# A sort by one-hot products: the comparison's column numbers in PSUM, and another order of the stages in a round

## The edit

The column numbers 0 to 48 are copied once, as 32-bit floats, to the last 49 columns of the PSUM bank that holds the prefix sums (these use its first 392 columns). `both_hot` in the sort reads them there, and no longer from the 16-bit table in SBUF. On VectorE `hot` moves from the third place of the round to the second, behind `bump`. On TensorE `prefix` moves from the first place to the third, behind `same` and `late`, and waits until the comparison of the following step is done, so that it doesn't write the bank while VectorE reads the numbers there.

```diff
-def both_hot(kn, e, out, i):
+def both_hot(kn, e, out, i, numbers=None):
+    numbers = kn.iotah[:, 0:NB] if numbers is None else numbers
     return e.tensor_tensor(out, kn.khh[:, :, bass.ds(i * GT, GT)].unsqueeze(3).to_broadcast([P, 2, GT, NB]),
-                           kn.iotah[:, None, None, 0:NB].to_broadcast([P, 2, GT, NB]), ALU.is_equal)
+                           numbers[:, None, None, :].to_broadcast([P, 2, GT, NB]), ALU.is_equal)
...
     def build(r):
+        numbers = r["prefix"][:, BANK - NB:BANK]
...
             e.tensor_copy(r["upto"][:, 3, GT - 1, :], kn.start[:, 1, :]).then_inc(r["bumped"], 1)
+            ch(e.tensor_copy(numbers, kn.iota[:, 0:NB]))
+            ch.wait()
...
-                both_hot(kn, e, r["ohhi"][:, st.quad, :, :, :], st.i).then_inc(r["hot"], 1)
+                both_hot(kn, e, r["ohhi"][:, st.quad, :, :, :], st.i, numbers).then_inc(r["hot"], 1)
...
-            run_steps(e, ch, [(bump, 2), (place, 3), (hot, 0), (finish, 3)], n, 4)
+            run_steps(e, ch, [(bump, 2), (hot, 0), (place, 3), (finish, 3)], n, 4)
...
             def prefix(st):
-                wait_step(e, r["hot"], st)
+                e.wait_ge(r["hot"], min(st.i + 2, n) if isinstance(st.i, int) else st.i + 2)
...
-            run_steps(e, ch, [(prefix, 1), (same, 1), (late, 3), (rank, 2), (drank, 2), (early, 2)], n, 4)
+            run_steps(e, ch, [(same, 1), (late, 3), (prefix, 1), (rank, 2), (drank, 2), (early, 2)], n, 4)
```

## The program it belongs to

```python
edge_index = jnp.stack([src, dst])
h = jnp.maximum(_layernorm(x, axis=-1), 0.0)
x = x + _L0_gnn_ref(h, edge_index, ...)       # attention over edges, sums by node
h = jnp.maximum(_layernorm(x, axis=-1), 0.0)
x = x + _L1_gnn_ref(h, edge_attr_64, ..., src, dst)   # segment_sum(g * xj_all[dst], src)
h = jnp.maximum(_layernorm(x, axis=-1), 0.0)
x = x + _L2_gnn_ref(h, edge_index, edge_weight, ...)
h = jnp.maximum(_layernorm(x, axis=-1), 0.0)
x = x + _L3_gnn_ref(h, edge_index, edge_attr_3, edge_attr_50, ...)  # segment_sum(W * x[dst], src)
```

## Baseline

| what | value |
|---|---|
| time, median of 3 runs | 8463.91 us (8461.17 to 8478.46) |
| profiled execution | 8405.21 us, its span 8403.5 us |
| TensorE matmul busy | 4811.4 us (57%) |
| VectorE busy | 4551.1 us (54%) |
| GpSimd busy | 4259.2 us (51%) |
| ScalarE busy | 2642.8 us (31%) |
| mean granted TensorE clock | 0.695 of full speed |

### Profiler output for the unedited kernel

How to read it: one execution, slowest core, us unless ns; L and a number is a source line. 1 busy time by engine, 2 the same in 40 slices (tenths; PEclk the granted TensorE clock), 3 DMA queues, 4 the chain that set the end, 5 groups by cost and what they waited for, 6 DMA issues and landing times. The chain is left out here.

```text
span 8403.5 us, 125007 instructions
## 1 busy us (share of the span) xinstructions
PE 4811.4 (57%) x25221; PEld 3650.2 (43%) x25222; DVE 4551.1 (54%) x14383; ACT 2642.8 (31%) x7366; POOL 4259.2 (51%) x4983
## 2 busy tenths in 40 slices
PE   6666666702444443664555455656656656867777
PEld 4444545502333333552444444334444444555555
DVE  8655555542333434674333334866666674555556
ACT  2334433402222222663000000833333333333333
POOL 0255555535666665345555554036666634555553
PEclk9877767755555555886565566877777776677767
DMA  1233333346111112542222221012222212222221
GB/s 52 66 100 110 108 107 105 110 33 63 42 42 42 44 43 61 125 100 50 58 58 58 57 59 44 0 51 64 64 63 64 63 39 53 55 53 55 55 54 44
DMA packets 833937, 528.63 MB, mean 63 GB/s; under 512 B 588596, under 2 KB 741000, under 8 KB 833416
## 3 DMA queue, kind: packets, MB, share of 16 engines
q1 hardware_dynamic: 702152, 261.57, 14.1%
q0 software_dynamic: 131648, 265.56, 11.2%
HBM read 399.11 MB, written 127.68 MB: 63 GB/s over the span
## 5 line engine op out<-in xcount | busy, mean ns | idle before, releaser
L1362 POOL DMA_INDIRECT l2e_rows<-l_rows,k_src_of x832 | 856.8, 1030 | 793.6 <-POOLq L224 370.9
L826 POOL DMA_INDIRECT src_records<-sort_rec,sort_idx x784 | 763.2, 973 | 697.0 <-DVEq L719 431.7
L1362 POOL DMA_INDIRECT spare<-l_rows,k_dst_of x784 | 747.8, 954 | 710.8 <-DVE l3e_prod L2410 290.0
L1227 POOL DMA_INDIRECT dst_rows<-l0d_out,l0d_idx x832 | 837.6, 1007 | 495.5 <-issue 238.0
L1362 POOL DMA_INDIRECT table<-l_rows,k_dst_of x784 | 739.9, 944 | 637.9 <-DVE l1e_prod L1600 313.1
L879 DVE TENSOR_TENSOR spare<-spare,l1e_pR 128x128 f32 x832 | 238.4, 286 | 852.6 <-DMA l0m_rows<-dst_rows 697.1
L1186 PE MATMUL l0d_pX<-table,l0d_ohT 128*128 x1664 | 433.9, 436 | 343.4 <-ACT l0d_ohT L1204 237.1
L1570 PE MATMUL l1e_pG<-k_weights,table 64*128 64x128 f32 x1568 | 224.4, 432 | 668.1 <-ACT table L1591 427.3
L2241 PE MATMUL l2e_pR<-l2e_z,l2e_oh 128*128 128x128 f32 x1664 | 313.4, 347 | 451.0 <-DVE both L879 314.7
L1186 PEld LDWEIGHTS l0d_pX<-table,l0d_ohT 128*128 128x128 f32 x1664 | 370.5, 309 | 394.5 <-issue 394.3
L2342 PE MATMUL l3e_pH<-table,k_weights 50*128 50x256 f32 x784 | 353.3, 541 | 320.0 <-DMA run_ml<-both 303.3
(11 more groups left out here) (418 smaller groups left out, 13510.4 us busy)
## 6 DMA issues: line engine op xcount, KB each, us to landing
l0m_rows<-dst_rows SPq DMA_DIRECT2D x196, 264.0 KB, 2.9
sort_rows<-lo_rows SPq DMA_DIRECT2D x196, 256.0 KB
sort_rec<-rec SPq DMA_DIRECT2D x98, 472.0 KB
l2e_lrow<-dst_local SPq DMA_DIRECT2D x208, 128.0 KB
table<-src_records SPq DMA_DIRECT2D x196, 128.0 KB
table<-src_records SPq DMA_DIRECT2D x196, 100.0 KB
dst_rows<-l0d_out,l0d_idx POOLq DMA_INDIRECT x832
l2e_rows<-l_rows,k_src_of POOLq DMA_INDIRECT x832
```

Source lines behind the costliest of these rows:

```text
L826: e.indirect_dma_start(kn.by_src_rec[:, :], bass.IndirectOffsetOnAxis(ap=r["idx"][:, st.quad, j:j + 1], axis=0), r["rec"][:, st.quad, j, : ...
L1227: e.indirect_dma_start(kn.by_dst[:, :], bass.IndirectOffsetOnAxis(ap=r["idx"][:, st.quad, j:j + 1], axis=0), r["out"][:, st.quad, j, :], N ...
L1362: e.indirect_dma_start(r["rows"][:, i % ring, j, 0:width], None, table[:, :], bass.IndirectOffsetOnAxis(ap=columns[:, i * G + j:i * G + j ...
```

## On the chip

Run time stayed within half a per cent, up by 0.42%.

The changed kernel takes 8487.1 us (median of 12 runs, 8480.6 to 8516.2); the kernel before, run between them, 8454.4 us (12 runs). The ratio is 1.0042, 95% interval 1.003 to 1.0055: slower by 33 us. The profiled execution of the changed kernel is 8492.2 us, its span 8490.5 us.

The account below looks back on a forecast made before the run. The sort's round was taken as set by the TensorE-VectorE hand-over and a hold once per four-round pass. Saving 73 us, less some 10 given back, against 48 added gave about -14 us: 8450 us, range 8385 to 8515 us.

Parts of the forecast that it names:

- a hold comes once in every loop pass: In the sort, VectorE waits 12.23 us after the bump once per pass of four rounds; the reordering removes none of it.
- The gain of 73 us: On TensorE, prefix sums no longer open the round or wait for the bump: about 73 us saved in the whole sort.
- The 10 us that VectorE's own work was to take back: VectorE's own work of about 8 us a round gives back some 10 us of the 73 us saved.
- The cost of 48 us: After a hold, TensorE's prefix sums come after one lookup: about 2 us in each of 24 passes, 48 us.
- The comparison at 0.96 us with the PSUM operand: On VectorE, the comparison reading its numbers from PSUM should take about the same as before, 0.96 us.
- The strongest way to a slower end: TensorE stops at the last lookup every round; the comparison's 0.96 us stands on the loop 98 times: 94 us, 8558 us.

## Afterwards

### Why the prediction was wrong

**What decided it: the holds come from long runs of GpSimd's indirect DMAs, and the change makes more of them.** A hold is a stretch in which TensorE starts one matmul at a time and VectorE and ScalarE wait for it. Once GpSimd has issued indirect DMAs without a pause for 6 to 8 us, TensorE nearly stops: in one such run of the changed kernel it started 57 matmuls in the first 6 us and 17 in the last 12.8 us, a pick started 14.4 us after the last matmul that it needs, and all went on 2.3 us after the last DMA. One step's 8 DMAs take 10 us; when the next step's follow at once, the first pick then waits mostly 8 to 15 us. In the traces two steps run together 20 times in the kernel before and 33 times in the changed one, and VectorE's idle stretches over 5 us rise from 23 to 45. When GpSimd waited until the last step's DMAs had landed before it sent the next step's, the kernel before took 8191.1 us in place of 8437.3, and the changed one 8204.1 us: the gap of 33 us shrank to 13, inside the scatter of four runs each. Making GpSimd send two steps at once slowed the kernel before by 58 us with no other edit. By the Trainium skill, page "SBUF — State Buffer", section "Who interferes with whom", DMA never contends with a compute engine and TensorE never waits on anyone. That section is about ports of SBUF, and by it alone the added wait could only cost. It gave 246 us, so here the measurement decides; whether the conflict lies in those ports no run shows.

**The step that failed: that a hold comes once in every loop pass and that the reordering removes none of it and adds none.** The prediction took one wait of VectorE, 12.23 us, for a fixed cost of the loop, paid once in every four rounds whatever the order of the stages. The number was near for the kernel before (23 idle stretches over 5 us in 98 rounds), but that was chance: in the changed kernel there are 45 in the same 98 rounds, 421 us in place of 249, and with GpSimd's wait between the steps 2 are left (11 us), though the loop is the same. The rows needed for this were at hand: in the trace of the kernel before GpSimd's DMAs stood beside the hold, in a run of 16 that ended 2.4 us before it (1012.2 against 1014.56 us).

```profile
1011.25 0.95 POOL L826 DMA_INDIRECT src_records<-sort_rec,sort_idx  x1 [0.30 <-issue]
```

**The gain of 73 us, from prefix sums that need not wait for the bump: the wait went, the time didn't come.** The wait did vanish (52.0 us in 1000 before, no row after). But it set no limit: with TensorE's new order alone, which also removes it, the kernel took 110 us more, and in the fastest kernel of all, the one before with GpSimd's wait between the steps, it is 82.4 us. The 10 us that VectorE's own work was to take back were tested by no run.

**The cost of 48 us, from prefix sums that come after a lookup once in every pass:** the lookups do wait longer for VectorE's scores, 45.9 us in the whole sort where it was 15.8 us. That this is near the 48 us says little, since those were counted on a hold per pass. Nor is this wait shown to be the loss: it is 30.1 us in 1000 in the changed kernel, and 68.4 us in the fastest one.

**The comparison at 0.96 us with the PSUM operand:** right. Its 98 instances have a median of 960 ns after and 962 ns before. The added wait of the prefix sums for the next comparison costs nothing that the runs can tell (8497.2 us with it, 8502.5 us without it, numbers in SBUF both times).

**The strongest way to a slower end** was given as the comparison standing on the loop in every round, 94 us. The kernel is slower, but not by that: the orders don't add up as delays would (with VectorE's new order alone +44 us, with TensorE's alone +110, with both +59). With the orders it changes how many steps' DMAs run together: 33, 46 and 37 times. Why each order gives just its number wasn't shown. Nor was the means by which the DMAs hold TensorE: whether their issue, their descriptors, their writes or how many of them are under way does it no run tells apart.

### What to carry to other kernels

When several engines stop together and start together, look for what ran beside them: put the held instructions next to every DMA issue in the timeline before pricing waits between engines. Long unbroken runs of GpSimd's indirect DMAs were the limit here, and a wait for the last batch to land was worth 246 us (2.9%), more than twice what any order of the stages changed. In a pipeline that switches between free running and holds, removing a short wait need not make it faster, and here it didn't; count the holds in both traces first, over all instructions and not in one row of the waits.

### What the runs showed of the hardware

In this sort TensorE's rate depends on how long GpSimd has been issuing indirect DMAs: over all unbroken runs of the changed kernel 8.0 matmuls a us in the first 6 us, 1.2 a us beyond 8 us. In the slow part matmuls start singly, and a result whose last matmul started at 1035.21 us was acted on at 1049.61 us; whether the matmul itself or the news of it was late the trace doesn't tell. A hold once in a loop pass would fit the Trainium skill's page "Runtime: NRT & Kernel Launch", section "Instruction fetch mechanics", by which a taken branch to a target outside the fetched window stalls an engine. The trace doesn't bear it out here: no instruction traffic is listed in 1000 us of the loop, and the holds went when only GpSimd's sends were spaced. The granted clock went from 1.00 to 0.50 within the hold, and was 0.78 in the 6.8 us of free running that followed (58 matmuls, against 57 in the 6 us before the hold at 0.82).
